# Graph layer with a message network: the build one-hots made one tile at a time from one source tensor each

**Trace summary.** How to read it: one execution, slowest core, us unless ns; L and a number is a source line. 1 busy time by engine, 2 the same in 40 slices (tenths; PEclk the granted TensorE clock), 3 DMA queues, 4 the chain that set the end, 5 groups by cost and what they waited for, 6 DMA issues and landing times.

```text
span 2675.3 us, 57208 instructions
## 1 busy us (share of the span) xinstructions
PE 2061.5 (77%) x21651; PEld 1755.1 (66%) x21651; DVE 1309.5 (49%) x4334; ACT 975.2 (36%) x2419; POOL 1704.8 (64%) x1659
## 2 busy tenths in 40 slices
PE   5766667777777677778777778787788888999998
PEld 5555555656656566667666666666666767778886
DVE  6655555555555556556555555555555551111122
ACT  3334344444444344444444444344444441000111
POOL 6777777777777777777777777777777771000000
PEclk9988888887888888888888888889989998999997
DMA  3445544544444444333333333333232226999995
GB/s 88 130 165 176 169 149 165 165 159 139 142 139 148 128 128 128 126 118 115 116 109 103 107 96 94 84 96 85 74 81 74 65 61 233 402 374 384 371 352 158
DMA packets 422424, 414.29 MB, mean 155 GB/s; under 512 B 288562, under 2 KB 374178, under 8 KB 416000
## 3 DMA queue, kind: packets, MB, share of 16 engines
q1 hardware_dynamic: 369348, 354.89, 38.3%
q0 software_dynamic: 52064, 53.17, 8.5%
q10 hardware_dynamic: 732, 2.48, 0.3%
HBM read 258.64 MB, written 151.74 MB: 153 GB/s over the span
## 4 chain that ended last, share of the span: by engine, by line
POOL 62%; issue 19%; PE 9%; DMA 9%; DVE 1%; DVEq 0%; SPq 0%; ACT 0%; POOLq 0%
POOL rows L608 62%; DMA stage<-adjacency 8%; PE pair L1032 5%; PE pair L1039 1%; PE pair L1022 1%; PE pair L1045 1%; PE pair L864 1%; DMA x_all<-in_x_dram 1%; PE pair L852 0%; DVEq L1363 0%; PE pair L960 0%; PE pair L1053 0%; DVE nodes L1368 0%; SPq L490 0%; DMA table<-h 0%
## 5 line engine op out<-in xcount | busy, mean ns | idle before, releaser
L608 POOL DMA_INDIRECT rows<-table,idx x1616 | 1662.5, 1029 | 512.1 <-issue 492.2
L721 ACT COPY stage<-pair 128x300 f32<-128x300 f32 x1616 | 622.9, 414 | 700.7 <-PE pair L946 698.2
L946 PE MATMUL pair<-bld 128*128 128x300 bf16 x4848 | 818.1, 317 | 4.5 <-DVE bld L1329 4.5
L923 PE MATMUL pair<-w1b,rings 128*128 128x128 f32 x1616 | 310.7, 352 | 534.8 <-DVE rings L1305 534.8
L923 PEld LDWEIGHTS pair<-w1b,rings 128*128 128x128 f32 x1616 | 263.6, 247 | 593.4 <-DVE rings L1305 593.0
L946 PEld LDWEIGHTS pair<-bld 128*128 128x128 bf16 x4848 | 553.6, 121 | 136.1 <-DVE bld L1329 7.9
L1329 DVE TENSOR_TENSOR bld<-bld,part 128x512 bf16<-128x512 bf16 x1212 | 431.4, 409 | 0.0
L1323 DVE TENSOR_TENSOR bld<-iota_lo,lo 128x512 bf16<-128x512 f16 x404 | 172.4, 427 | 476.1 <-PE pair L946 473.0
L1325 DVE TENSOR_SCALAR bld<-iota_key,key 128x300 bf16<-128x300 f16 x1616 | 383.1, 300 | 0.0
L1305 DVE TENSOR_TENSOR rings<-rows,pair 128x512 f32<-128x512 f32 x202 | 138.3, 685 | 468.5 <-DMA rows<-table,idx 468.5
L1032 PE MATMUL pair<-stage,h 125*64 125x96 f32 x5870 | 298.3, 253 | 26.4 <-DMA stage<-adjacency 23.7
(11 more groups left out here) (131 smaller groups left out, 781.0 us busy)
## 6 DMA issues: line engine op xcount, KB each, us to landing
stage<-adjacency SPq DMA_DIRECT2D x270, 480.0 KB, 9.4
rings<-in_edge_attr_dram SPq DMA_DIRECT2D x202, 256.0 KB, 2.8
adjacency<-stage SPq DMA_DIRECT2D x28, 1200.0 KB
rows<-table,idx POOLq DMA_INDIRECT x1616
adjacency<-stage SPq DMA_DIRECT2D x20, 1080.0 KB
adjacency<-stage SPq DMA_DIRECT2D x20, 960.0 KB
adjacency<-stage SPq DMA_DIRECT2D x20, 840.0 KB
adjacency<-stage SPq DMA_DIRECT2D x20, 720.0 KB
```

The lines of the kernel that those rows point to most:

```text
L608: pool.indirect_dma_start(out=rows[:, slot, t, :], out_offset=None, in_=table, in_offset=bass.IndirectOffsetOnAxis(ap=idx[:, g, t:t + 1], ...
L721: act.copy(tiles[:, g % STAGE, :, t * WT:(t + 1) * WT], build_bank[i % 3][:, 0:KEYS].rearrange("p (h w) -> p h w", w=WT)).then_inc(tile_ke ...
L923: last = pe.matmul(bank[:, a * P:(a + 1) * P], eaT[:, slot, a, :], w1b2[:, :], start=True, stop=True)
L946: last = pe.matmul(build_bank[i % 3][:, 0:KEYS], hot_w[q % 2][k][:, :, u], hot_key[q % 2][:, u, :], start=(k == 0), stop=(k == PARTS - 1))
```

**Timings so far.**

| what | value |
|---|---|
| time, median of 3 runs (range) | 2669.47 us (2666.57 to 2673.79) |
| the profiled execution: its time, its span | 2677.11 us, 2675.3 us |
| busy over the span: TensorE, VectorE, ScalarE, GpSimd | 77%, 49%, 36%, 64% |
| from 1000 to 1600 us: GpSimd, TensorE, VectorE busy | 462.5, 460.7, 331.7 us of 600 |
| from 2200 us to the end: TensorE busy, share of the DMA engines | 432.2 us of 475.3, 0.88 |
| the chain that ended last, over the span | GpSimd's gathers 62%, issue 19%, TensorE 9%, DMA 9%, VectorE 1% |

**Computes.**

```python
h  = relu(layernorm(x))
m  = relu(concat(h[src], edge_attr) @ W1 + b1) @ W2 + b2     # one message per edge
a  = segment_sum(m, dst)
x  = x + relu(concat(h, a) @ U1 + c1) @ U2 + c2
h2 = relu(layernorm(x))
x  = x + segment_sum(h2[src] * edge_weight[:, None], dst)
```

**Patch.** Each of the eight ring slots now holds one tile's operands. For every tile VectorE runs three two-step tensor_scalars (compare a row of numbers with the edge's low part, multiply by one weight part, both scalars per partition) over 126 elements, and one tensor_scalar compare over 300. They replace, for every four tiles, one comparison of two tensors, four tensor_scalar compares and three products of two tensors over 512 elements. The rows of numbers are read as 3 rows with a gap behind each; the destinations are written as 2 rows. `lo` and its numbers are bf16 now, and the columns from 126 up are cleared once. TensorE waits for each tile where it waited for each four, and VectorE runs four tiles ahead of the group that it starts. The arithmetic of the other parts is as before.

```diff
 CN = NP * BLK
 BC = BLK * D
 WT = 6
-PARTS = 3
 FAR = -20000.0
 ROUND = 12582912.0
 SLACK = 31.0
 STAGE = 4
+HOTS = 8
+AHEAD = 4
+ROWS = 3
+PARTS = 3
 SPLIT = 3
 PIECES = 10
 SLOTS = 4
...
         idx = sb("idx", [P, GROUPS, T], I32)
         rel = sb("rel", [P, GROUPS, T])
         key = sb("key", [P, GROUPS, T], F16)
-        lo = sb("lo", [P, GROUPS, T], F16)
+        lo = sb("lo", [P, GROUPS, T], BF16)
         part = [sb(f"part{k}", [P, GROUPS, T], BF16) for k in range(PARTS)]
 
         rings = sb("rings", [P, 3 * TWO * T * D + TWO * T * (D + 1)])
...
         key_now = sb("key_now", [P, T])
 
 
-        QW = 2 * P
-        KW = 2 * KEYS
-        bld = sb("bld", [P, 2 * (QW + PARTS * QW + KW)])
+        bld = sb("bld", [P, max(HOTS * (PARTS * P + KEYS) // 2, 2 * GROUPS * T)])
         bld_bf = bld[:, :].bitcast(BF16)
-        assert 2 * GROUPS * T <= 2 * (QW + PARTS * QW + KW) and PIECES * 4 * BLK * GC <= STAGE * ROW
-
-        def quad(at, n):
-            return bld_bf[:, 2 * at:2 * at + 4 * n].rearrange("p (e t) -> p e t", t=4)
-
-        hot_eq = [quad(s * QW, P) for s in range(2)]
-        hot_w = [[quad(2 * QW + s * (PARTS * QW + KW) + k * QW, P) for k in range(PARTS)] for s in range(2)]
-        hot_key = [bld_bf[:, 2 * at:2 * at + 4 * KEYS].rearrange("p (t c) -> p t c", t=4)
-                   for at in (2 * QW + PARTS * QW, 2 * QW + 2 * PARTS * QW + KW)]
+        assert PIECES * 4 * BLK * GC <= STAGE * ROW
+        hot_w = bld_bf[:, 0:HOTS * PARTS * P].rearrange("p (s k e) -> p s k e", s=HOTS, k=PARTS)
+        hot_key = bld_bf[:, HOTS * PARTS * P:HOTS * (PARTS * P + KEYS)].rearrange("p (s c) -> p s c", s=HOTS)
         wgt = bld[:, 0:GROUPS * T].rearrange("p (g t) -> p g t", t=T)
         w_left = bld[:, GROUPS * T:2 * GROUPS * T].rearrange("p (g t) -> p g t", t=T)
         s_back = bld[:, 0:SLOTS * COLS].rearrange("p (s c) -> p s c", s=SLOTS)
         u_side = bld[:, 512:512 + 2 * P].rearrange("p (s c) -> p s c", s=2)
         u_turn = bld[:, 768:768 + 2 * D].rearrange("p (s f) -> p s f", s=2)
         place_hot = bld[:, 896:896 + 4 * W].rearrange("p (s c) -> p s c", s=2)
-        iota_key = sb("iota_key", [P, KEYS], F16)
-        iota_lo = sb("iota_lo", [P, P, 4], F16)
+
+        LO = 126
+        iota_key = sb("iota_key", [P, ROWS, KEYS // ROWS + 2], F16)
+        iota_lo = sb("iota_lo", [P, ROWS, LO // ROWS + 2], BF16)
+        assert NP <= LO and LO % (2 * ROWS) == 0 and KEYS % (2 * ROWS) == 0
         s_stage = sb("s_stage", [P, 2, COLS])
 
         ident = sb("ident", [P, P])
...
             pool.wait_ge(ones_set, 1)
             pool.memset(acc1[:, :], 0.0).then_inc(consts_set, 1)
             pool.memset(hid[:, :, :, D:D + 1], 1.0).then_inc(consts_set, 1)
-            pool.iota(iota_key[:, :], [[1, KEYS]], base=0, channel_multiplier=0,
-                      allow_small_or_imprecise_dtypes=True).then_inc(iotas_set, 1)
-            pool.iota(iota_lo[:, :, :], [[1, P], [0, 4]], base=0, channel_multiplier=0,
-                      allow_small_or_imprecise_dtypes=True).then_inc(iotas_set, 1)
+            for of, n in ((iota_key, KEYS // ROWS), (iota_lo, LO // ROWS)):
+                pool.iota(of[:, :, 0:n], [[n, ROWS], [1, n]], base=0, channel_multiplier=0,
+                          allow_small_or_imprecise_dtypes=True).then_inc(iotas_set, 1)
             pool.wait_ge(src_loaded, 80)
             for h in range(2):
                 n = HALF[h]
...
 
             def build_tile(g, t):
                 i = g * T + t
-                q, u = i // 4, i % 4
-                if u == 0:
-                    pe.wait_ge(quad_made, q + 1)
+                pe.wait_ge(tile_hot, i + 1)
                 wait_count(pe, tile_kept, i - 2)
                 for k in range(PARTS):
-                    last = pe.matmul(build_bank[i % 3][:, 0:KEYS], hot_w[q % 2][k][:, :, u], hot_key[q % 2][:, u, :],
-                                     start=(k == 0), stop=(k == PARTS - 1))
+                    last = pe.matmul(build_bank[i % 3][:, 0:KEYS], hot_w[:, i % HOTS, k, :],
+                                     hot_key[:, i % HOTS, :], start=(k == 0), stop=(k == PARTS - 1))
                 last.then_inc(tile_built, 1)
 
             def direct(b, half):
...
 
             def over_window(ap):
                 return ap.rearrange("p (t o) -> p t o", o=1).to_broadcast([P, T, W])
-
-            def over(ap, n):
-                return ap.rearrange("p (o t) -> p o t", o=1).to_broadcast([P, n, 4])
 
             def at_group(table, g):
                 return table[:, g, :] if isinstance(g, int) else table[:, ds(g, 1), :].rearrange("p o t -> p (o t)")
...
                 wait_step(dve, acc_added, g - 1)
                 dve.tensor_tensor(to, to, sum_bank[0:D + 1, 0:W], ALU.add).then_inc(acc_added, 1)
 
-            def make_quad(q):
-                g, t = q // 2, q % 2 * 4
-                wait_count(dve, tile_built, 4 * (q - 1))
-                dve.tensor_tensor(hot_eq[q % 2], iota_lo[:, :, :], over(lo[:, g, t:t + 4], P), ALU.is_equal).then_inc(eq_made, 1)
-                for u in range(4):
-                    dve.tensor_scalar(hot_key[q % 2][:, u, :], iota_key[:, :], key[:, g, t + u:t + u + 1], None,
-                                      ALU.is_equal)
-                dve.wait_ge(eq_made, q + 1)
+            def paired(ap):
+                return ap.rearrange("p (a b) -> p a b", a=2)
+
+            def make_tile(i):
+                g, t = i // T, i % T
+                wait_count(dve, tile_built, i - HOTS + 1)
                 for k in range(PARTS):
-                    last = dve.tensor_tensor(hot_w[q % 2][k], hot_eq[q % 2], over(part[k][:, g, t:t + 4], P), ALU.mult)
-                last.then_inc(quad_made, 1)
+                    dve.tensor_scalar(paired(hot_w[:, i % HOTS, k, 0:LO]), iota_lo[:, :, 0:LO // ROWS],
+                                      lo[:, g, t:t + 1], part[k][:, g, t:t + 1], ALU.is_equal, ALU.mult)
+                dve.tensor_scalar(paired(hot_key[:, i % HOTS, :]), iota_key[:, :, 0:KEYS // ROWS],
+                                  key[:, g, t:t + 1], None, ALU.is_equal).then_inc(tile_hot, 1)
 
             def add_up(c, up):
                 wait_step(dve, up_made, c)
...
                 normalise(2, c, chunked(row_all, c), h2_staged)
 
             def fast_groups():
-                make_quad(0)
-                make_quad(1)
+                dve.memset(hot_w[:, :, :, LO:P], 0.0)
+                for i in range(AHEAD):
+                    make_tile(i)
                 for s in range(GROUPS + 6):
                     if s < GROUPS:
                         add_product(s, s, q_bank)
                         make_hot(s)
                     if 1 <= s <= GROUPS:
                         add_sums(s - 1)
-                    for q in (2 * s + 2, 2 * s + 3):
-                        if q < 2 * GROUPS:
-                            make_quad(q)
+                    for i in range(s * T + AHEAD, (s + 1) * T + AHEAD):
+                        if i < TILES:
+                            make_tile(i)
                     for c in range(CHUNKS):
                         if s == SUMMED[c] + 3:
                             add_up(c, mid_bank[0:NP, 0:BC])
```

More of the change, by code:

```diff
@@ L8 @@
 F32 = mybir.dt.float32
-I32 = mybir.dt.int32
 BF16 = mybir.dt.bfloat16
 F16 = mybir.dt.float16
+I32 = mybir.dt.int32
 AX_X = mybir.AxisListType.X
@@ L325, in build @@
         kept_dve = sem("kept_dve")
-        w_split = sem("w_split")
         cols_made = sem("cols_made")
@@ L356, in build @@
         group_done = sem("group_done")
-        eq_made = sem("eq_made")
-        quad_made = sem("quad_made")
+        tile_hot = sem("tile_hot")
+        w_split = sem("w_split")
         tile_built = sem("tile_built")
@@ L1280, in _ @@
             dve.tensor_copy(part[2][:, :, :], w_left).then_inc(w_split, 1)
+            dve.wait_ge(w_split, 5)
             dve.wait_ge(base_made, 1)
             dve.wait_ge(kept_dve, 8)
-            dve.wait_ge(w_split, 5)
             dve.wait_ge(iotas_set, 2)
```

**After the run.** Change in run time: -4.1%.

The changed kernel takes 2562.46 us (median of 8 runs, 2559.96 to 2564.87) where the kernel before, in the same sessions, took 2671.63 us. The ratio is 0.9591, with a 95% interval of 0.9577 to 0.9606: 109 us less, inside the range and 6 us above the predicted time.

The account below looks back on a forecast made before the run. GpSimd's 1616 back-to-back gathers were taken to bound the loop; 132 us of excess less 15 us that stays gave 2669 - 117 = 2552 us, with a few us for waits 2556 us, 8 times in 10 between 2538 and 2595.

Parts of the forecast that it names:

- The main cause: In the group loop, VectorE's two-tensor operations hold up GpSimd's gathers: 82 ns each over 1616, 132 us on the path.
- The size of the gain: The loop over the groups gives back about 117 us: 132 us of gather excess, less perhaps 15 us that stays.
- 15 us for the two-tensor operation that stays: In the loop, the smaller two-tensor operation for the destination one-hot stays and still stalls gathers, perhaps 15 us.
- The few us that the prediction added for waits: TensorE has room, though less than before, so a few us were added for waits: from 2552 to 2556 us.
- The rival: VectorE's new one-source operations hold GpSimd up as two-tensor ones did: 335 us of stalls, about 2870 us; slower given 0.05.
- Its 2870 us for this case: Whole-kernel time if VectorE's one-source builds stall GpSimd at 0.22 of 1535 us of work, 335 us.
- The rule behind it: On VectorE, one-source operations contend with GpSimd only in a two-port mode, which the unequal rows should avoid; no size given.
- VectorE's room: Per group, VectorE's builds take 7.6 us and other operations some 1.4 us of a 10.0 us gather period, leaving 1 us.

**Why the prediction was right, and where its terms were off.**

- **The main cause.** The weight products of the kernel before, multiplications of two tensors in SBUF on VectorE, held up the indirect gathers that GpSimd issues, and these run back to back and set the time of the loop. With those products alone left out of the old kernel it took 2561.80 us against 2676.66; with products of two tensors put into the changed kernel it took 2757.05 us against 2562.46. In each run the change of the mean gather (1029 to 960 ns, 957 to 1075 ns), times 1616, gives the change of the time within 4 us.
- **The size of the gain.** The prediction took the whole difference between mean and median gather, 132 us, as stall and left 15 us for the two-tensor operation that stays, the destination one-hot: 117 us. The gathers gave back 116.2 us from the first to the last start, closer than the terms were. Of the old time above 0.945 us for each gather, 105.9 us lay in gathers that began under the products, 11.0 us under the two-tensor comparison, 5.1 us under the key compares, 7.3 us under the destination one-hot, and 5.8 us in the first gathers, beside VectorE's work ahead of the loop. The change leaves that work alone, and its 5.8 us stay; the destination one-hot now costs some 14.2 us, twice as much as before. So 20 us stay where the prediction left 15. Against that the unhindered gather became 3 ns shorter (median 947 to 944 ns), which is 4.8 us that the prediction did not foresee and no run explains. The two misses cancel, and that part of the close hit is luck. The few us that the prediction added for waits are not in the trace: GpSimd's idle time between the gathers is 492.2 us of issue before and after. And 116.2 us are what the two profiled executions show, whose spans differ by 119.4 us; the medians differ by 109.
- **The rival: the new one-source operations hold GpSimd as well.** As written they don't: 1315 gathers began under them and averaged 0.944 us. It is the unequal rows that see to that. Read as two rows, like the destinations, the same operations kept VectorE busy for less time (three of 126 elements and one of 300 took 142 us less in all) and the gathers became longer, 999 ns, so that the kernel took 2629.87 us. The rival was real, but worth 67 us and not the 335 us of stalls that the prediction priced it at, and the change as written avoids it. (Its 2870 us for this case also leaves out the 15 us that stay: 2552 + 335 is 2887.)
- **The rule behind it.** The Trainium skill (SBUF — State Buffer, Who interferes with whom) has it that a VectorE instruction with two SBUF inputs contends with a GpSimd instruction that reads SBUF, and one with a single input only in a two-port mode. By that rule the trace agrees, with 1.248 us against 0.945 for gathers that began under the products and under none, and with 999 against 957 ns for equal and unequal rows. The Trainium skill (Vector Engine (DVE) Microarchitecture Reference, 5.1 Performance modes) makes the two-port modes depend on the outermost dimension being even, or odd and of equal size, in source and destination. The runs agree with that as well: 3 rows read onto 2 written left the gathers at 957 ns, 2 onto 2 gave 999 ns. In which mode an operation ran no trace shows.
- **VectorE's room was mis-sized.** The prediction bounded a group's builds at 7.6 us, taking each new operation as no dearer than an old 300-element compare (237 ns). The timeline shows 1.01 us for each tile, 8.1 us for a group, and VectorE is busy for 1498 us of 1600, so 0.6 us of a group of 10.1 us are left and not 1 us. Both new forms are dearer than was reckoned: the two-step operation with two scalars takes 326 ns for 126 elements, where a one-step compare of the same 126 elements took 268 ns, and the compare of 300 elements read as three rows takes 356 ns, where the old one took 300 ns.
- **What the prediction did not price: the hand-over.** With so little room, VectorE can't afford to wait for TensorE. With the eight tiles handed over in fours, and eight made ahead in place of four, the changed kernel took 2815.04 us, with gathers of 948 ns but 306.5 us of GpSimd waiting for VectorE's sums. The hand-over tile by tile shortens no gather; with these operations it, or the shorter lead that goes with it, is a condition of the gain. The two were not tried apart.
- **Not the cause: TensorE's clock.** The mean granted clock over the profiled run, as a share of full speed, is 0.951 after the change and 0.886 before. The old kernel without its weight products had 0.895 and the same time as the changed one, so the clock moved with the change and did not carry it.

**What to carry to other kernels.**

Where an engine's back-to-back instructions set the time, compare the mean with the median of one: a gap that their waits do not explain is time inside them, and sorting them by what the other engines were running at their start names the culprit. An operation of two SBUF tensors on VectorE can cost the kernel time through GpSimd's gathers while VectorE itself has room to spare; a scalar per partition in place of the second tensor can pay even when it raises VectorE's busy share from 55% to 94%. Then check the hand-over, because a full engine can't take waits that an idle one hid.

**What was not expected of the hardware.**

- What VectorE runs when a gather starts, and at times what it begins in the next 0.15 us, decides the gather's length. With two-tensor products in the new ring, a gather that began 0.03 us after three of them took 1.47 us, and one that began among compares of one tensor its usual 0.94 us. After the change twelve gathers took 1.36 to 1.44 us; in them the destination one-hot, an operation on two tensors, began 0.07 to 0.15 us after the gather.
- A one-source operation in a form that VectorE runs faster is not free for GpSimd. Equal rows shortened VectorE's builds by 142 us and lengthened the gathers by 68 us.
- A second operand that is one value repeated 126 times (read with a step of 0) counts as a tensor all the same. 24 such products in a group cost GpSimd 175 us of stalls over the run (the sum above 0.945 us of the gathers that began under them), and the 6 products over 512 elements of the old kernel cost 106 us.
- The hold goes both ways. With equal rows 431 of VectorE's 4848 operations over 126 elements took over 0.4 us (0.51 us on average), and all but one of these ended 0.01 to 0.03 us after the end of the gather that they had begun under; with unequal rows none took over 0.35 us.
